# A fused LoRA MLP and quantized linear layer on one core: gate 0 and up 0 taken together, opening transfers reordered, and the adapter products' t made by halves

## Chip, cores and metric

The kernel runs on 1 core of a Trainium2 chip (TensorE, VectorE, ScalarE, GpSimd and the Sync engine, with 16 DMA engines behind the queues that Sync and GpSimd issue to). The metric is device time in microseconds. Before the change the median of 3 runs is 1784.68 us (1784.13 to 1785.88).

## The reference

Two layers, each added to its input. Tokens are 32 sequences of 64 with 1024 features:

```python
# layer 0: MLP with one of 16 adapters (rank 16) for each sequence
gate = x @ W_gate.T + 0.5 * (x @ A_gate[i].T) @ B_gate[i].T    # 1024 -> 2752
up   = x @ W_up.T   + 0.5 * (x @ A_up[i].T)   @ B_up[i].T
act  = silu(gate) * up
x    = x + act @ W_down.T + 0.5 * (act @ A_down[i].T) @ B_down[i].T
# layer 1: weights snapped to a codebook of 32 values, in groups of 128
delta = lora_B @ lora_A * 0.5
norm  = (weight + delta) / exp(scale_log)
w_eff = codebook_value(norm) * exp(scale_log) + delta
x     = x + x @ w_eff.T
```

## The kernel before, in words

**Precision.** Every float32 operand of a matmul is cut in two parts of the reduced format fp32r. ScalarE "rounds" it (hi, a copy, `copy` on line 559), VectorE "splits" it (lo = raw - hi: `split_unit` 764, `split_x` 771, `split_b` 787). TensorE then makes three products, hi*hi, hi*lo, lo*hi (lines 1127 to 1129). Each piece of weight therefore goes DMA, ScalarE, VectorE, TensorE.

**Tiling.** The 2048 tokens form four groups of 512. For each group the first layer is a series of units, each 128x1024 weights (0.5 MB): U_G0 = 0 and U_UP0 = 1 are gate and up of output tile 0, units 2 and 3 hold the adapters' A matrices, unit 4 is gate 1, unit 5 up 1, unit 6 gate 2 and so on, then a mixed unit, three units of A_down and 24 of W_down. A gate, up or down unit is 24 matmuls of 128x512; an A unit is 32 of 128x256. Raw weights have two buffers (`w_raw`, unit c in c % 2), hi and lo four (`w_hi`, `w_lo`, slot c % 4). A raw buffer is free when its unit is split (`load_unit`, line 229).

**Adapters.** The eight sequences of a group have eight adapters. The A units give t = x @ A in PSUM (`t_wide`, line 1202), four pairs of sequences over two units; each result is in parts that are added. `place_gu` on ScalarE (585) and on VectorE (947) adds the three parts, masks, rounds and splits t and copies it to `t_gu`: one chain over all 512 columns once both A units are done. `lora_pair` (1181) then multiplies it with an output tile's B (`b_stack`, three copies of `b_raw`) into the open PSUM tiles of gate and up. B for the pairs comes from a table `bgu_gathered` in DRAM which the Sync queue fills with eight DMAs of 352 KB for each group (`gather_b`, 264); the first B is read from the source directly (line 295). The A_down and B_down tables are filled in the same way (`gather_d`), as are the next group's.

**Second layer's weights.** Between its splits VectorE makes the effective weights in pieces of 256 or 384 columns, 71 steps each (`piece_steps`), of thresholds that `codebook` (line 814) makes once, in 23 small steps. They need the reciprocal of the scales (line 834), which GpSimd stores in DRAM. TensorE's part is `delta` (1161).

**Order of the opening.** Every queue's order is written by hand, with semaphores between. Sync (277 to 305): the indices, gate 0, four parts of x (two tiles each), up 0, then the eight adapter numbers are loaded into registers (283), A unit 0 (four DMAs), the first B (eight of 16 KB), A unit 1, unit 4, two copies of B, four gathers, unit 5, four gathers. ScalarE (627 to 637) and VectorE (791 to 834) follow that order; VectorE has the codebook's steps in three parts between (820 to 826). TensorE (`ffn`, 1186): gate 0, up 0, A 0, A 1, gate 1 (unit 4), lora 0, delta, then up 1 (unit 5), lora 1, gate 2 (unit 6), up 2 (unit 7), lora 2 ... in a loop over four groups. ScalarE's and VectorE's group code starts with the same opening (648 to 660 and 1023 to 1030); the last group is a copy of its own there.

Of the kernel before, what the change touches and what calls it, by code (L numbers as in the profile page):

```python
# [12 lines left out]
P = 128  # L13
# [15 lines left out]
HALF_TG = TG // 2  # L29
UNIT = KT * P  # L30
# [38 lines left out]
def build(nc, x_in, idx_in, code_in, w_in, agu_in, bgu_in, ad_in, bd_in, qw_in, slog_in, qa_in, qb_in,  # L69
          mask_gu_in, out):  # L70
    ctx = ExitStack()
    with ctx:
# [63 lines left out]

        FIRST_PARTS = (slice(0, 2), slice(2, 4), slice(4, 6), slice(6, KT))
# [23 lines left out]
        b_first_loaded = sem("b_first_loaded")  # L161
        b_loaded, q_loaded, q_ab_loaded = sem("b_loaded"), sem("q_loaded"), sem("q_ab_loaded")
# [35 lines left out]
        def a_parts(c):  # L198

            for h, w in enumerate((w_hi, w_lo)):
                tiles = by_tile(w, c % SLOTS)
                hi, lo = tiles[:, :, 0:NARROW], tiles[:, :, NARROW:P]
                if is_ad(c):
                    yield hi, lo, raw_by_tile(c, False)[:, :, h * NARROW:(h + 1) * NARROW]
                else:
                    raw = w_raw[:, c % 2, :].rearrange("p (m b c k) -> p k m b c", m=2, b=2, k=KT)[:, :, :, h, :]
                    yield (hi.rearrange("p k (m c) -> p k m c", m=2), lo.rearrange("p k (m c) -> p k m c", m=2), raw)

# [14 lines left out]
        def _(sp):  # L224
# [39 lines left out]
            def gather_b(g, s, b, one):  # L264
                rows, pair = slice(b % 2 * RANK, b % 2 * RANK + RANK), bass.ds(s * 2 + b // 2, 1)
                sp.dma_start(bgu_g[bass.ds(g, 1), :, rows, pair, :].rearrange("a t k c n -> (a t) (k c) n"),
                             bgu_in[one, :, :, :].rearrange("a t k n -> (a t) k n")).then_inc(b_gathered, 16)
# [24 lines left out]
            load_a_first(0)  # L292
            for b in range(BG):
                rows = slice(b % 2 * RANK, b % 2 * RANK + RANK)
                sp.dma_start(b_raw[rows, b // 2, :],
                             bgu_in[first[b], 0, :, :].rearrange("a r n -> (a r) n")).then_inc(b_first_loaded, 16)
            load_a_first(1)
            load_unit(4, 0, w_in[4 - U_P, :, :])
            wait(b_first_loaded, 16 * BG)
            for c in range(1, 3):  # L300
                sp.dma_start(b_raw[32 * c:32 * c + 32, :, :], b_raw[0:32, :, :]).then_inc(b_loaded, 16)
            for b in range(BG):
# [9 lines left out]
            def ffn(g, last):  # L312
# [3 lines left out]
                def before(c):  # L316

                    if 7 <= c <= 5 + 2 * NT and c % 2 == 1:
# [32 lines left out]
                wait(b_gathered, (g + 1) * (16 * BG))  # L351
                with loop(sp, 2) as i:
                    for k in range(16):
                        if k % 4 == 0:

                            gather_d(g, i, k // 4, adapter(g, i * 4 + k // 4))
                        if k % 4 == 2 and not last:

# [3 lines left out]
                        if k % 2 == 1:  # L362
                            q = i * 8 + (k + 1) // 2
                            load_b(g * LN_B + q,
                                   bgu_g[bass.ds(g, 1), bass.ds(q, 1), :, :, :].rearrange("a t r c n -> (a t r) c n"), 2 * P)
                        load_unit(6 + k, half + i * 8,
                                  w_in[bass.ds(i * 16 + (6 + k - U_P), 1), :, :].rearrange("a p n -> (a p) n"))

                wait(d_gathered, (g + 1) * (2 * 16 * BG))
                for c in range(38, U_FFN):  # L370
# [8 lines left out]
                if not last:  # L379
                    wait(b_gathered, (g + 2) * (16 * BG))  # L380
                    load_b((g + 1) * LN_B, b_source(g + 1, 0), 2 * P)
                    unit(U_FFN + 4)
                    unit(U_FFN + 5)

# [37 lines left out]
            with loop(sp, NG - 1) as g:  # L422
                ffn(g, False)
# [133 lines left out]
        def _(act):  # L557
# [3 lines left out]
            def round_unit(c, half, last=False):  # L561

                act.wait_ge(w_loaded[c % 2], 16 * (half + (c // 2 + 1 + MORE_LOADS)))
# [12 lines left out]
            def round_b(n, width):  # L576
                act.wait_ge(b_loaded, 16 * (3 * n + 2))
# [7 lines left out]
            def place_gu(g):  # L585

                copy(gated[0:NARROW, 1, :].rearrange("r (s n) -> r s n", s=NPAIR),
                     t_wide[NARROW:P, :].rearrange("r (s w n) -> r s w n", s=NPAIR, w=2)[:, :, 0, :]).then_inc(t_lower, 1)
                act.wait_ge(t_masked_s, 2 * g + 1)
                copy(t_rounded[0:NARROW, :], t_masked[0:NARROW, :]).then_inc(t_rounded_s, 1)  # L590
                act.wait_ge(t_rounded_s, 2 * g + 1)
                for c in range(2):
                    for m in range(2):
                        last = copy(t_gu[32 * c:32 * c + 32, m, :, :],
                                    f32(t_rounded[32 * m:32 * m + 32, :]).rearrange("r (s n) -> r s n", s=NPAIR))
                last.then_inc(t_hi_placed, 1)

            def lower_d():
                for h in range(2):
                    copy(gated[0:NARROW, 1, h * HALF_TG:(h + 1) * HALF_TG], td_ps[h][NARROW:P, 0:HALF_TG]).then_inc(t_lower, 1)  # L600

            def place_t(n, rows_in, sets, dst):

                act.wait_ge(t_masked_s, n + 1)
                copy(t_rounded[0:rows_in, :], t_masked[0:rows_in, :]).then_inc(t_rounded_s, 1)
                act.wait_ge(t_rounded_s, n + 1)
# [763 lines left out]
```

## Time and profile before

| | |
|---|---|
| median of 3 runs | 1784.68 us (1784.13 to 1785.88) |
| the profiled execution | 1783.46 us, span of its trace 1781.9 us |
| TensorE busy | 1755.5 us (99%), 8192 matmuls |
| VectorE busy | 1505.7 us (85%) |
| ScalarE, GpSimd busy | 648.3 (36%), 155.6 us (9%) |
| DMA | 288.87 MB, mean 162 GB/s |
| TensorE's share of the chain that ended last | 95% |

The page counts an engine as busy while an instruction runs; PE is TensorE, PEld its weight loads, DVE VectorE, ACT ScalarE, POOL GpSimd, SPq the Sync engine's queue. Matmuls are pipelined and their ends are modelled, so differences of starts tell more than durations. "Idle before" in brackets names what the engine waited for.

### The profile page before, as it was taken

How to read it: one execution, taken by the hardware profiler on the slowest of the kernel's cores; microseconds unless marked ns; L12 is line 12 of the kernel's file. 1: busy time of each engine (PE TensorE's matmuls, PEld its weight loads, DVE VectorE, ACT ScalarE, POOL GpSimd, SP SyncE).
4: the chain of work that ended last, by engine and by line, in shares of the span. 5: the costliest groups of instructions: out<-in, count | busy, mean ns of one | idle time of the engine just before them, and what ended most of it. 6: DMA issues, size and time to landing. Idle time of an engine off the chain costs nothing.

```text
span 1781.9 us, 28161 instructions
## 1 busy us (share of the span) xinstructions
PE 1755.5 (99%) x8192; PEld 1466.2 (82%) x8192; DVE 1505.7 (85%) x2964; ACT 648.3 (36%) x815; POOL 155.6 (9%) x292
## 2 busy tenths in 40 slices
PE   6999999999999999999999999999999999999999
PEld 5788888888888888888888888888888888888887
DVE  5798997988898898987998998987999898896554
ACT  4433334324433334224433344224433343222321
POOL 4000000110000000010000001011000010000000
PEclk9899999999999999999999999999999999999999
DMA  7655543554555544454555545454444445445553
GB/s 213 191 175 180 164 135 132 180 173 130 193 178 170 157 150 146 167 165 149 185 170 174 163 120 179 155 167 146 158 154 144 141 129 182 152 144 193 188 189 101
DMA packets 161520, 288.87 MB, mean 162 GB/s; under 512 B 17938, under 2 KB 99490, under 8 KB 161074
## 3 DMA queue, kind: packets, MB, share of 16 engines
q1 hardware_dynamic: 149010, 256.96, 43.8%
q0 software_dynamic: 12448, 31.33, 7.0%
q14 instruction: 53, 0.43, 0.1%
q8 instruction: 9, 0.15, 0.0%
HBM read 266.91 MB, written 44.11 MB: 175 GB/s over the span
## 4 chain that ended last, share of the span: by engine, by line
PE 95%; DMA 2%; DVE 2%; SPq 1%; issue 1%; ACT 0%; DVEq 0%; ACTq 0%
PE gate_ps L1127 9%; PE gate_ps L1129 9%; PE gate_ps L1128 9%; PE up_ps L1127 8%; PE up_ps L1129 8%; PE up_ps L1128 8%; PE t_wide L1127 6%; PE out_ps L1127 6%; PE t_wide L1129 6%; PE t_wide L1128 6%; PE out_ps L1129 6%; PE out_ps L1128 6%; PE gate_ps L1157 2%; PE up_ps L1157 2%; PE t_wide L1242 1%; PE gate_ps L1242 1%
## 5 line engine op out<-in xcount | busy, mean ns | idle before, releaser
L559 ACT ACTIVATE w_hi<-w_raw 128x1024 fp32r<-128x1024 f32 x320 | 341.9, 1069 | 825.2 <-PE up_ps L1129 242.5
L764 DVE TENSOR_TENSOR w_lo<-w_raw,w_hi 128x1024 fp32r<-128x1024 f32 x300 | 366.7, 1222 | 129.2 <-ACT w_hi L559 125.6
L877 DVE COPY_PREDICATED room<-q_mask,code_ps 128x256 f32<-128x256 uint8 (+1 forms) x840 | 361.2, 480 | 2.9
L1127 PE MATMUL gate_ps<-x_both,w_hi 128*128 128x512 f32 (+1 forms) x712 | 282.8, 397 | 9.0 <-DVE x_both L771 9.0
L1129 PE MATMUL gate_ps<-x_both,w_lo 128*128 128x512 f32 (+1 forms) x712 | 279.4, 392 | 0.0
L1128 PE MATMUL gate_ps<-x_both,w_hi 128*128 128x512 f32 (+1 forms) x712 | 279.0, 392 | 0.0
L871 DVE TENSOR_SCALAR q_mask<-room,thr 128x256 uint8<-128x256 f32 (+1 forms) x840 | 271.8, 365 | 4.1 <-issue 3.4
L1127 PE MATMUL up_ps<-x_both,w_hi 128*128 128x512 f32 x672 | 262.7, 391 | 0.2 <-DVE w_lo L764 0.2
L1129 PE MATMUL up_ps<-x_both,w_lo 128*128 128x512 f32 x672 | 262.3, 390 | 0.0
L1128 PE MATMUL up_ps<-x_both,w_hi 128*128 128x512 f32 x672 | 262.2, 390 | 0.0
L1127 PEld LDWEIGHTS gate_ps<-x_both,w_hi 128*128 128x128 f32 x712 | 135.2, 190 | 35.5 <-DVE x_both L771 9.3
L559 ACT ACTIVATE b_stack<-b_raw 96x1024 fp32r<-96x1024 f32 (+1 forms) x120 | 112.4, 937 | 139.8 <-PE out_ps L1129 71.9
L1129 PEld LDWEIGHTS gate_ps<-x_both,w_lo 128*128 128x128 f32 x712 | 134.5, 189 | 28.4
L1128 PEld LDWEIGHTS gate_ps<-x_both,w_hi 128*128 128x128 f32 x712 | 134.9, 190 | 25.9
L1129 PEld LDWEIGHTS up_ps<-x_both,w_lo 128*128 128x128 f32 x672 | 126.6, 188 | 26.7
L1127 PEld LDWEIGHTS up_ps<-x_both,w_hi 128*128 128x128 f32 x672 | 126.7, 189 | 26.3 <-DVE w_lo L764 0.7
L1128 PEld LDWEIGHTS up_ps<-x_both,w_hi 128*128 128x128 f32 x672 | 126.7, 189 | 25.7
L787 DVE TENSOR_TENSOR b_stack<-b_raw,b_stack 32x1024 fp32r<-32x1024 f32 (+1 forms) x120 | 128.8, 1073 | 13.9 <-ACT b_stack L559 10.5
L1127 PE MATMUL out_ps<-act_both,w_hi 128*128 128x512 f32 x336 | 131.9, 393 | 0.0
L1127 PE MATMUL t_wide<-act_both,w_hi 128*128 128x512 f32 x336 | 131.7, 392 | 0.0
L1129 PE MATMUL t_wide<-act_both,w_lo 128*128 128x512 f32 x336 | 131.0, 390 | 0.0
L1129 PE MATMUL out_ps<-act_both,w_lo 128*128 128x512 f32 x336 | 131.0, 390 | 0.0
(163 smaller groups left out, 2398.7 us busy)
## 6 DMA issues: line engine op xcount, KB each, us to landing
w_raw<-w_in SPq DMA_DIRECT2D x268, 512.0 KB, 3.6
b_raw<-bgu_gathered SPq DMA_DIRECT2D x261, 128.0 KB, 2.5
w_raw<-weff_scratch SPq DMA_DIRECT2D x32, 512.0 KB, 4.1
bgu_gathered<-bgu_in SPq DMA_DIRECT2D x32, 352.0 KB
x_scratch<-x POOLq DMA_DIRECT2D x32, 256.0 KB, 4.0
out<-x SPq DMA_DIRECT2D x31, 256.0 KB, 2.6
ad_gathered<-ad_in SPq DMA_DIRECT2D x32, 192.0 KB
w_raw<-ad_gathered SPq DMA_DIRECT2D x12, 512.0 KB, 3.3
```

The lines of the kernel that those rows point to most:

```text
L559: return nc.scalar.activation(dst, src, ACT.Copy)
L764: done = nc.vector.tensor_tensor(by_tile(w_lo, c % SLOTS), raw_by_tile(c, last), f32(by_tile(w_hi, c % SLOTS)), ALU.subtract)
L787: nc.vector.tensor_tensor(b_stack[rows, :, 0:width], b_raw[rows, :, 0:width], f32(b_stack[rows, :, 0:width]), ALU.subtract).then_inc(b_spl ...
L871: add(lambda: nc.vector.tensor_scalar(q_mask[:, 2 * (i % 3) + chain, 0:width], w, thr[:, first + i + 1:first + i + 2], None, ALU.is_gt), a ...
L877: add(lambda: nc.vector.copy_predicated(target, q_mask[:, 2 * (i % 3) + chain, 0:width], code_of.to_broadcast([P, width])), after=0, befor ...
L1127: mm(out_ap, w_hi_ap, m_hi, start=start, stop=False)
L1128: mm(out_ap, w_hi_ap, m_lo, start=False, stop=False)
L1129: return mm(out_ap, w_lo_ap, m_hi, start=False, stop=stop)
L1157: last = mm(out_tile[:, pair * P:(pair + 1) * P], b_ap[:, pair, :], t_ap[:, pair, :], start=False, stop=stop and pair == NPAIR - 1)
L1242: last = mm(td_ps[h][:, :], w[:, c % SLOTS, tile], act_both[:, t:t + FT + 1:FT, cols], start=t == 0, stop=False)
```

## The change

- `first_units`: in group 0 TensorE takes gate 0 and up 0 in turns of two tiles. Up 0's weights are loaded behind x part 0, rounded and split in two halves.
- 17 matmuls on a zeroed tile (`WARM`) run before them; the zeros come from a memset and one Silu activation.
- Sync: four adapter numbers ahead of A unit 0, four behind; unit 4 goes to a buffer of its own (`w_first`, in `gated`) right behind A 0; A 1 next; the first B and the second B (`b_second`, in `x_raw`) are read directly; units 5 and 6, then gathers of output tiles 2 to 5 alone (`EARLY`), unit 7, and the rest of the gathers among the next eight unit loads. In all groups units 6 and 7 and the second B are loaded ahead of the loop, and the gathers stand behind the loads in it. Group 0 of this queue is written out.
- `opening(g)` on ScalarE and VectorE: the A results of unit 0 are joined, masked, rounded and placed while A unit 1 runs, then those of unit 1. It replaces `place_gu`, and for groups 1 to 3 it stands at the end of the loop body. TensorE's `next_units` likewise, and its last group is a copy.
- `codebook` runs as one block behind split 7; the reciprocal ahead of join 1.

```diff
+WARM = 17
+EARLY = 6
+        w_first = gated[:, :, :].rearrange("p a n -> p (a n)")
+        b_second = x_raw[0:6 * RANK, :, :].rearrange("p a (b n) -> p (a b) n", n=2 * P)
...
 (sync)
             for part, loaded in zip(FIRST_PARTS, x_first_loaded):
                 sp.dma_start(x_staged[:, part, :], x_in[0, :, part, :]).then_inc(loaded, 16)
-            load_unit(U_UP0, None, w_in[1, :, :])
+                if part.start == 0:
+                    load_unit(U_UP0, None, w_in[1, :, :])
             wait(idx_ready, 1)
-            first = [adapter(0, b) for b in range(BG)]
+            first = [adapter(0, b) for b in range(BG // 2)]
...
             load_a_first(0)
+            sp.dma_start(w_first, w_in[4 - U_P, :, :]).then_inc(w_first_loaded, 16)
+            first += [adapter(0, b) for b in range(BG // 2, BG)]
+            load_a_first(1)
...
+            load_b_rows(b_raw, 0, range(BG), b_first_loaded)
+            wait(x_split, FIRST_PARTS[0].stop)
+            load_b_rows(b_second, 1, range(BG // 2), b_second_loaded)
+            wait(b_first_loaded, 16 * BG)
+            copy_b(b_raw, b_loaded)
+            load_unit(5, 0, w_in[5 - U_P, :, :])
+            load_b_rows(b_second, 1, range(BG // 2, BG), b_second_loaded)
+            load_unit(6, 0, w_in[6 - U_P, :, :])
             for b in range(BG):
-                if b == BG // 2:
-                    load_unit(5, 0, w_in[5 - U_P, :, :])
-                gather_b(0, b // 4, b % 4, first[b])
+                if b == 2:
+                    wait(b_second_loaded, 16 * BG)
+                    copy_b(b_second, b_second_copied)
+                if b == 6:
+                    load_unit(7, 0, w_in[7 - U_P, :, :])
+                gather_b(0, b // 4, b % 4, first[b], slice(2, EARLY), b_early_gathered)
...
+                def pairs(i):
                     for k in range(16):
+                        load_unit(8 + k, half + i * 8,
+                                  w_in[bass.ds(i * 16 + (8 + k - U_P), 1), :, :].rearrange("a p n -> (a p) n"))
+                        if k % 2 == 0:
+                            q = i * 8 + (2 + k // 2)
+                            load_b(g * LN_B + q,
+                                   bgu_g[bass.ds(g, 1), bass.ds(q, 1), :, :, :].rearrange("a t r c n -> (a t r) c n"), 2 * P)
+                        if k % 4 == 1:
                             gather_d(g, i, k // 4, adapter(g, i * 4 + k // 4))
+                        if k % 4 == 3 and not last:
+                            gather_a(g + 1, i, k // 4, one)
+                            gather_b(g + 1, i, k // 4, one)
+                        if first_group and i == 0 and k < BG:
+                            gather_b(0, k // 4, k % 4, first[k], slice(EARLY, FT), b_rest_gathered)
...
 (scalar)
+            def opening(g, first=False):
+                done(U_G0)
+                if first:
+                    act.wait_ge(w_first_loaded, 16)
+                    copy(w_hi[:, 0, :], w_first).then_inc(w_rounded, 4)
+                    act.wait_ge(w_split, 5)
+                else:
+                    round_unit(4, half)
+                    round_b(g * LN_B, 2 * P)
+                    done(U_UP0)
+                    round_unit(5, half)
+                lower_gu(g, 0)
+                round_gu(g, 0)
+                lower_gu(g, 1)
+                place_hi(g, 0)
+                round_gu(g, 1)
+                if first:
+                    copy(b_stack[:, :, :], b_raw[:, :, :]).then_inc(b_rounded, 1)
+                place_hi(g, 1)
+                if first:
+                    round_unit(5, half)
+                round_unit(6, half)
+                act.wait_ge(lora_done, g * FT + 1)
...
+                silu_pair(g * FT, 0)
+                round_act(g * FT, 0, act_hi[:, 0:1, :])
+                round_unit(7, half)
...
 (vector)
+            def opening(g, first=False):
+                done(U_G0)
+                if first:
+                    dve.wait_ge(w_rounded, 5)
+                    nc.vector.tensor_tensor(w_lo[:, 0, :], w_first, f32(w_hi[:, 0, :]), ALU.subtract).then_inc(w_split, 1)
+                else:
+                    split_unit(4, base + 4)
+                    split_b(g * LN_B, 2 * P)
+                    split_unit(5, base + 5)
+                join_gu(g, 0)
+                sum_gu(g, 0)
+                if first:
+                    nc.vector.reciprocal(e_recip, e_scale).then_inc(scale_ready, 1)
+                join_gu(g, 1)
+                place_lo(g, 0)
+                sum_gu(g, 1)
+                place_lo(g, 1)
+                if first:
+                    split_b(0, 2 * P)
+                    split_unit(5, base + 5)
+                split_unit(6, base + 6)
+                split_b(g * LN_B + 1, 2 * P, b_second if first else b_raw)
+                product(g * FT, 0)
+                split_act(g * FT, 0, slice(0, 1))
+                split_unit(7, base + 7)
+                if first:
+                    codebook(range(0, len(chain)))
...
 (tensor)
+            def first_units():
+                for at in range(0, KT, 2):
+                    for c, out_ap in ((U_G0, gate_ps[0]), (U_UP0, up_ps[0])):
+                        if c == U_UP0 and at < KT // 2:
+                            pe.wait_ge(up_first_split, 1)
+                        else:
+                            pe.wait_ge(w_split, c + 1)
+                        for k in range(at, at + 2):
+                            pe.wait_ge(x_split, k + 1)
+                            cols = slice(k * P, (k + 1) * P)
+                            last = three(out_ap[:, :], w_hi[:, c, cols], w_lo[:, c, cols], x_hi[:, k, :], x_lo[:, k, :], k == 0)
...
+            pe.wait_ge(zero_rounded, 1)
+            for _ in range(WARM):
+                mm(out_ps[1][:, :], t_rounded[:, 0:P], t_rounded[:, :], start=True, stop=True)
+            first_units()
+            with loop(pe, NG - 1) as g:
+                ffn(g, False)
+            ffn(NG - 1, True)
```

`join_gu` and `sum_gu` are the two adds and the mask of the old `place_gu` over 256 columns; `place_lo` subtracts the rounded t straight into `t_gu` (and for the second half also makes one of ScalarE's four copies per half), `place_hi` are ScalarE's copies.

## Rows read from the trace of the kernel before

**Rows 1.** The page: TensorE's and the other engines' busy time.
```profile
PE 1755.5 (99%) x8192; PEld 1466.2 (82%) x8192; DVE 1505.7 (85%) x2964; ACT 648.3 (36%) x815; POOL 155.6 (9%) x292
```

**Rows 2.** Waits of TensorE, whole span: us in total, times, longest.
```profile
PE gate_ps L1157 <- ACT t_gu L559: 7.1, 4, 4.5
PE gate_ps L1157 <- DVE b_stack L787: 5.2, 4, 4.3
```

**Rows 3.** TensorE in order of time, opening: start, us, instruction [idle before].
```profile
9.03 0.79 PE L1127 MATMUL gate_ps<-x_both,w_hi 128*128 128x512 f32 x1 [9.03 <-DVE x_both L771]
...
17.16 0.50 PE L1127 MATMUL up_ps<-x_both,w_hi 128*128 128x512 f32 x1 [0.22 <-DVE w_lo L764]
...
22.75 1.11 PE L1202 MATMUL t_wide<-x_both,w_hi 128*128 128x256 f32 x8
...
27.08 2.08 PE L1202 MATMUL t_wide<-x_both,w_hi 128*128 128x256 f32 x8 [2.26 <-DVE w_lo L762]
...
30.52 0.39 PE L1127 MATMUL gate_ps<-x_both,w_hi 128*128 128x512 f32 x1
...
40.67 1.11 PE L1157 MATMUL gate_ps<-t_gu,b_stack 96*128 96x128 f32 x4 [4.52 <-ACT t_gu L559]
...
54.99 1.12 PE L1157 MATMUL gate_ps<-t_gu,b_stack 96*128 96x128 f32 x4 [4.31 <-DVE b_stack L787]
...
64.26 0.39 PE L1127 MATMUL up_ps<-x_both,w_hi 128*128 128x512 f32 x1
```

**Rows 4.** TensorE in order of time, the same places in group 1.
```profile
444.42 0.66 PE L1157 MATMUL gate_ps<-t_gu,b_stack 96*128 96x128 f32 x4 [0.89 <-ACT t_gu L559]
...
451.60 0.66 PE L1157 MATMUL gate_ps<-t_gu,b_stack 96*128 96x128 f32 x4 [0.32 <-DVE b_stack L787]
...
458.23 0.39 PE L1127 MATMUL up_ps<-x_both,w_hi 128*128 128x512 f32 x1
```

**Rows 5.** Windows: PE, PEld, DVE, ACT, POOL busy (x), PEclk, DMA, GB/s.
```profile
27.00:30.50 3.50, 3.42 (x16) 3.42 (x17) 2.60 (x5) 1.68 (x2) 0.00 (x0) 0.53 0.81 225
...
43.00:47.00 4.00, 4.00 (x11) 3.13 (x11) 0.00 (x0) 0.00 (x0) 2.07 (x4) 0.50 0.79 251
...
444.00:448.00 4.00, 3.58 (x21) 3.18 (x22) 1.78 (x2) 1.36 (x3) 1.40 (x3) 1.00 0.40 134
```

**Rows 6.** ScalarE in order of time, opening.
```profile
7.62 1.15 ACT L559 ACTIVATE x_both<-room 128x512 fp32r<-128x512 f32 x2 [1.83 <-DMA room<-x_in]
9.61 1.16 ACT L559 ACTIVATE x_both<-room 128x512 fp32r<-128x512 f32 x2 [0.84 <-DMA room<-x_in]
12.20 2.27 ACT L559 ACTIVATE x_both<-room 128x512 fp32r<-128x512 f32 x4 [1.43 <-DMA room<-x_in]
...
16.32 1.25 ACT L559 ACTIVATE w_hi<-w_raw 128x512 fp32r<-128x512 f32 x1 [0.62 <-DMA w_raw<-agu_in]
...
24.94 0.43 ACT L559 ACTIVATE qb_hi<-t_masked 128x256 fp32r<-128x256 f32 x1
...
34.31 1.06 ACT L559 ACTIVATE w_hi<-w_raw 128x1024 fp32r<-128x1024 f32 x1 [5.63 <-DMA w_raw<-w_in]
...
37.99 2.55 ACT L559 ACTIVATE t_gu<-t_rounded 32x512 fp32r<-32x512 f32 x4
```

**Rows 7.** The Sync engine's queue in order of time, opening.
```profile
9.17 2.89 SPq L289 DMA_DIRECT2D w_raw<-agu_in  x4
...
17.76 2.81 SPq L289 DMA_DIRECT2D w_raw<-agu_in  x4
...
22.97 3.82 SPq L266 DMA_DIRECT2D bgu_gathered<-bgu_in  x4
```

**Rows 8.** VectorE in order of time, opening.
```profile
23.32 0.20 DVE L813 COPY code_ps<-code 128x32 f32<-128x32 f32 x1
...
58.47 1.23 DVE L764 TENSOR_TENSOR w_lo<-w_raw,w_hi 128x1024 fp32r<-128x1024 f32 x1 [1.07 <-ACT w_hi L559]
...
64.09 1.22 DVE L787 TENSOR_TENSOR b_stack<-b_raw,b_stack 32x1024 fp32r<-32x1024 f32 x1
```

More of the change, by code:

```diff
@@ L361, in ffn @@
                             gather_b(g + 1, i, k // 4, one)
[L362 to L367, printed above, removed]
+                        if first_group and i == 0 and k < BG:
+                            gather_b(0, k // 4, k % 4, first[k], slice(EARLY, FT), b_rest_gathered)
+                if first_group:
+                    for i in range(2):
+                        pairs(i)
+                else:
+                    with loop(sp, 2) as i:
+                        pairs(i)
                 wait(d_gathered, (g + 1) * (2 * 16 * BG))
-                for c in range(38, U_FFN):
+                for c in range(40, U_FFN):
                     unit(c)
@@ L420, in second @@
                         load(c)
-            with loop(sp, NG - 1) as g:
-                ffn(g, False)
+            ffn(0, False, True)
+            with loop(sp, NG - 2) as g:
+                ffn(g + 1, False)
             ffn(NG - 1, True)
@@ new lines, in round_gu, with place_hi @@
+            def round_gu(g, s):
+                act.wait_ge(t_summed, 11 * g + 3 * s + 3)
+                for m in range(2):
+                    nc.scalar.activation(by_token(t_rounded, s, m), by_token(t_rest, s, m), ACT.Copy,
+                                         scale=mask_gu[0:NARROW, BG // 2 + m:BG // 2 + m + 1]).then_inc(t_rounded_s, 1)
+            def place_hi(g, s):
+                act.wait_ge(t_rounded_s, 5 * g + 2 * s + 2)
+                for c in range(2 - s):
+                    for m in range(2):
+                        last = copy(t_gu[32 * c:32 * c + 32, m, 2 * s:2 * s + 2, :],
+                                    f32(by_pair(t_rounded[32 * m:32 * m + 32, :], s)))
+                last.then_inc(t_hi_placed, 1)
@@ L596, in place_gu @@
[L596 to L606, printed above, removed]
[L607 to L611 removed]
+                    for p in range(2):
+                        source = t_rounded[32 * p:32 * p + 32, :].rearrange("r (s p n) -> r s p n", s=2, p=2)[:, :, p, :]
+                        last = copy(d_dst(slice(32 * c, 32 * c + 32), 0, p), f32(source))
@@ L712, in ffn @@
                             round_ab(g * NPIECE + it + 6, PIECES[(it + 6) % NPIECE][1])
+                if not last:
+                    opening(g + 1)
             def second(g, last):
@@ L819, in _ @@
                 split_x(j, j, slice(j, j + 1), staged=True)
-                if j == KT // 2 - 1:
-                    dve.wait_ge(code_loaded, 16)
-                    codebook(range(0, 6))
-            split_unit(U_UP0, U_UP0)
-            codebook(range(6, 9))
-            split_unit(U_A, U_A)
-            codebook(range(9, len(chain)))
-            split_unit(U_A + 1, U_A + 1)
-            dve.wait_ge(unit_done, U_G0 + 1)
-            split_unit(4, 4)
-            split_ab(0, PIECES[0][1], q_b_first)
-            split_b(0, 2 * P)
-            dve.wait_ge(exp_step, EXP_STEPS)
-            nc.vector.reciprocal(e_recip, e_scale).then_inc(scale_ready, 1)
+                if j + 1 == FIRST_PARTS[0].stop:
+                    for n, half in enumerate(UP0_PARTS):
+                        dve.wait_ge(up_first_rounded, n + 1)
+                        done = nc.vector.tensor_tensor(w_lo[:, U_UP0, half], w_raw[:, U_UP0, half], f32(w_hi[:, U_UP0, half]),
+                                                       ALU.subtract)
+                        done.then_inc(up_first_split if n == 0 else w_split, 1)
+            halves = 0
+            for c in (U_A, U_A + 1):
+                for hi, lo, raw in a_parts(c):
+                    halves += 1
+                    dve.wait_ge(a_first_rounded, halves)
+                    last = nc.vector.tensor_tensor(lo, raw, f32(hi), ALU.subtract)
+                last.then_inc(w_split, 1)
+                if c == U_A:
+                    split_ab(0, PIECES[0][1], q_b_first)
+            dve.wait_ge(q_ab_split, 2)
             def piece_steps(n, width):
```

254 lines of the change are left out of this document (135 added, 119 removed).

## The prediction, on record before the change was run

> **What bounds the kernel now.** I read the engines' busy time first, then the waits of TensorE, TensorE's order of time, the granted clock in windows, and last the other engines' and the DMA queue's order of time. TensorE works for 1755.5 of 1781.9 us [rows 1]: it is the bound, and nothing that leaves its matmuls alone can bring more than the other 26.4 us plus what it loses while its clock is low. Its waits: 9.03 us before the first matmul, 2.26 before the second A unit, 4.52 before the first adapter product (lora pair 0), 4.31 before the second one, and in each later group 1.3 us or less in those last two places together [rows 2 to 4]. So all that is left stands in the first 65 us and at three group boundaries. The rest is packed: from 64.26 us on, group 0 has no wait of TensorE.
>
> The windows show what a wait costs besides itself [rows 5]: after 2.26 us of idle the granted clock of the next 3.5 us is 0.53, after the 4.52 us wait it is 0.50 (1.2 GHz instead of 2.4), while the 0.89 us wait at 443.5 leaves it at 1.00. Priced from the same work at both levels [rows 3, 4]:
> - gate 0 lasts from 9.03 to 16.94 us, 7.91; up 0, the same 24 matmuls, 17.16 to 22.75, 5.59: 2.3 lost.
> - A unit 1 takes 3.44 (27.08 to 30.52), A unit 0 took 2.07 (22.75 to 24.82): 1.4 lost.
> - lora 0, delta and up 5: 10.01 (40.67 to 50.68) against 6.86 in group 1 (444.42 to 451.28): 3.15 lost.
> - lora 1 and gate 6: 9.27 (54.99 to 64.26) against 6.63 (451.60 to 458.23): 2.65 lost.
>
> That is 9.5 us of slow clock beside 11.3 us of idle (0.22, 2.26, 4.52, 4.31) between 9.03 and 64.26. Of these 55.2 us, 34.4 is work at full clock. At the boundary to group 1 the two waits are 0.89 and 0.32 [rows 4]; for all three boundaries the totals leave 7.1 + 5.2 - 4.52 - 4.31 = 3.45 us [rows 2].
>
> **The change, part by part.** The start itself does not move: the first x part lands at 7.62 [rows 6], is rounded, split, and the first matmul comes at 9.03, as now. The zeros (a memset, one 128x512 activation behind the table load, some 3 us in) let TensorE run 17 matmuls from about 3 us: at up 0's pace of 0.23 us (24 in 5.59) they are 3.9 us, and gate 0's loss of about 2.3 comes on top and is paid here: some 6 us, so they end near 9.0, just as the real work comes. Taken: 2.3 us won; bound below: none, if zeros or their timing do not hold the clock; bound above: 2.3.
>
> **Gate 0 and up 0 together.** Up 0's weights take the place of x part 1: they land at 9.61, x part 1 at 12.20 [rows 6]. Up 0's first half is rounded and split by 10.95; TensorE has finished gate 0's first two tiles at 10.4: 0.55 us of wait. Up's two tiles end at 12.3; x part 1 is rounded and split at 13.5 (today's first part takes 1.4 us from landing to TensorE): 1.2 us of wait. Then each part brings 12 matmuls, 2.75 us, while parts come faster: both end near 21.8.
>
> **Transfers.** Five pieces of 0.5 MB land between 7.62 and 16.32 [rows 6], 1.74 us each. A unit 0 is the seventh piece in both versions: 16.3, split by 20. Behind it come unit 4 (to its own buffer, at 18.1) and A unit 1 at 19.8 to 20.3. Today A unit 0 is issued from 9.17 and A unit 1 from 17.76 [rows 7]; the change loads half of the index registers ahead of A 0, so that this starts when its buffer is free (7.1, after the first split) and ends at 10, loads the other half (some 2.5 us, half of what stands ahead of 9.17) and puts the eight small B loads behind A 1, whose issues so end near 15.8. ScalarE rounds it by 22.7, VectorE splits it by 23.8; TensorE, through with A 0 at 23.8, waits 0.1 (bounds 0 and 2.3, today's). Unit 4 is rounded 23.75, split 25.0, before A 1 ends at 25.8. Moved behind: the gathers of 352 KB, of which four are queued today ahead of unit 5 and hold it until 34.31 [rows 6, 7]; in their place stand units 5 and 6, which land by 28 and 30.5, then only 64 KB per adapter, and unit 7. The rest of the gathers, 2 MB, goes out between the next eight unit loads; in that stretch TensorE is six us per unit and a load needs about two, which hides them.
>
> **t by halves.** Today the chain is 32x512 copies, four in 2.55 us [rows 6], behind sums over 64x512. A half costs about 0.42 each, on VectorE too, by the 128x256 activation's 0.43 [rows 6]. VectorE: join 0 from 25.05, sum and mask to 26.8, the reciprocal (a half), join 1 to 28.2, place 0 to 29.05, sum 1 at 29.5, place 1 to 31.6, split of B to 32.85 (1.22, rows 8). ScalarE's side (lower, round, four copies, round, B's rounding of about 1, two copies) ends at 31.95, hidden. Gate 4 runs 25.8 to 31.3, so lora 0 waits 1.6 us, in place of 4.52. Bounds: 0 and 4.5. Up 5 needs unit 5's split, which is late next: ScalarE 33.0, VectorE 34.2, when the delta ends: 0.05.
>
> **Codebook late.** Its 23 tiny steps (0.20 for the last; rows 8) leave the gaps in which they are free today and stand as a block of 4.7 us after split 7, at about 40.3 to 45.0. What is queued behind them: split 8, eight steps of piece 0, split 9, product 1 and split B 2, which today run from 58.47 to 65.31 [rows 8], 6.85 us. So B 2 is ready at 52.0; TensorE, running up 5 to 39.7, lora 1, gate 6 to 46.05 and up 7 to 51.5, asks for it there: 0.5 us of wait (bounds 0 and 3.5, if VectorE is 3 us later than I have it). Today VectorE has 4.5 us in hand at that place: up 7 starts at 64.26 and ends near 69.8. GpSimd's queue moves only forward: it stores the reciprocal 4 us earlier, so that piece 0's data are there. Then it holds the pace as today, VectorE's pair of units being slightly shorter than TensorE's.
>
> **Group boundaries.** With unit 5 split ahead, the first half of t done under A unit 1, and B 1 and unit 7 after it, the chain ends 4.5 us after A 1, inside gate 4's 5.5, and the second B is ready 4 us early: both waits go, 3.45 us. Bounds 0 and 3.45. The copy of TensorE's group code and the Sync queue's unrolled one are costed at nothing: TensorE has no wait at today's loop ends.
>
> **Sum.** Waits left in the opening: 0.55 + 1.2 + 0.1 + 1.6 + 0.05 + 0.5 = 4.0, no slow clock. Saved there 20.8 - 4.0 = 16.8, and half a microsecond for matmul tails that no longer stand open before a wait: 17.3. With 3.45: 20.7. The profiled execution is 1783.46 (span 1781.9), so 1762.8; the median of the runs is 1.2 higher: **1764.0**.
>
> **Rivals.**
> 1. The clock falls all the same. TensorE idles 1.75 of the 3.1 us from 10.4 to 13.5, and again 1.6 at 31.3. For it: 2.26 us were enough at 24.8; against: 0.89 was not, nor 0.32 after it. Price: the 2.3 of the start and the 3.15 of lora 0 and up 5, 5.5 us: 1769.5. The Trainium skill (TensorE: Matmul & The Clock Gate, "What's actually happening") says that the monitor's window runs free of the kernel, so that the same idle may or may not cost the clock; by that rule 1769.5 is what some executions would show, and no row here decides it.
> 2. VectorE gets behind: t's halves take more handovers than I count, or the codebook block lands on the path. The wait at lora 0 is 3 and that before gate 8 is 2.5: 1767.5.
> 3. Only the opening gains and the boundaries keep their waits, as another wait (unit 6's split, place 1) steps in: 1767.5.
> 4. Slower. In all four groups the Sync queue now issues a unit's load first and the gathers behind it, with B loads between. If these delayed the unit loads, TensorE, which needs one per 5.9 us, would wait at each: with some 180 units the 20.7 us are eaten at 0.12 us each, and at 0.2 us each the kernel stands at 1764 + 36 = 1800. Against it: a load waits for the same split as today, and stands at the same place among the B loads, one gather earlier. And a late transfer makes TensorE wait nowhere behind the opening today.
>
> **Chances.** My forecast 0.52, the clock 0.18, VectorE late 0.14, boundaries without gain 0.10, slower 0.03, gain eaten to nothing 0.03. Low end: all waits in the opening at zero, 24.3 + 0.5: 1760, taken as 1759. High end: rival 1 with VectorE late too, 1772. Two tenths of a per cent, 3.6 us, is about what a measurement here can tell from no change; all cases but the last two are faster by more.
>
> **What would show it.** Right: TensorE busy from about 3 us, gate_ps and up_ps in turns from 9.0, the second A unit without a wait near 23.8, lora 0 at about 33, lora 1 with no wait, up 7 starting near 46.5 instead of 64.26, a clock of 1.00 in every window, no TensorE wait at 444, 838 and 1232 less 17. Wrong: a granted clock of 0.5 behind 12 us or behind lora 0, a wait of over 2 us before lora 0 or lora 2, unit 5 or 7 landing after their ScalarE turn, a TensorE wait for w_lo inside a group.

## The result, and the profile after

The changed kernel takes 1773.47 us (median of 4 runs, 1771.94 to 1775.11) against 1785.28 for the kernel before in the same comparison (4 runs, 1784.13 to 1786.1): ratio 0.9934, with a 95% interval of 0.9917 to 0.9952. That is faster by 11.8 us, and 9.5 above the 1764.0 of the forecast, outside its range. The profiled execution took 1772.06 us, its span is 1770.5 (before: 1783.46 and 1781.9).

The waits of TensorE over the whole span of the changed kernel come first (us in total, times, longest):

```profile
PE gate_ps L1280 <- DVE b_stack L881: 7.4, 5, 4.2
PE out_ps L1438 <- ACT t_rounded L687: 2.9, 1, 2.9
PE up_ps L1250 <- DVE w_lo L917: 1.0, 1, 1.0
PE gate_ps L1250 <- DVE x_both L865: 0.8, 1, 0.8
```

Against [rows 2] the line of the t half (`t_gu`) is gone, and the line of the B split (`b_stack`) has grown from 5.2 to 7.4 us. The list has no places; those are in TensorE's order of time:

```profile
2.93 6.24 PE L1438 MATMUL out_ps<-t_rounded 128*128 128x512 f32 x17 [2.93 <-ACT t_rounded L687]
9.01 0.39 PE L1250 MATMUL gate_ps<-x_both,w_hi 128*128 128x512 f32 x1
...
11.54 0.50 PE L1250 MATMUL up_ps<-x_both,w_hi 128*128 128x512 f32 x1 [1.00 <-DVE w_lo L917]
...
13.95 0.47 PE L1250 MATMUL gate_ps<-x_both,w_hi 128*128 128x512 f32 x1 [0.75 <-DVE x_both L865]
...
22.23 1.11 PE L1341 MATMUL t_wide<-x_both,w_hi 128*128 128x256 f32 x8
...
26.07 0.40 PE L1250 MATMUL gate_ps<-x_both,w_hi 128*128 128x512 f32 x1
...
32.19 0.66 PE L1280 MATMUL gate_ps<-t_gu,b_stack 96*128 96x128 f32 x4 [0.50 <-DVE b_stack L881]
...
39.45 0.66 PE L1280 MATMUL gate_ps<-t_gu,b_stack 96*128 96x128 f32 x4 [0.19 <-DVE b_stack L881]
...
45.94 0.39 PE L1250 MATMUL up_ps<-x_both,w_hi 128*128 128x512 f32 x1
...
55.70 1.11 PE L1280 MATMUL gate_ps<-t_gu,b_stack 96*128 96x128 f32 x4 [4.16 <-DVE b_stack L881]
...
65.14 0.39 PE L1250 MATMUL up_ps<-x_both,w_hi 128*128 128x512 f32 x1
...
452.26 0.66 PE L1280 MATMUL gate_ps<-t_gu,b_stack 96*128 96x128 f32 x4 [1.27 <-DVE b_stack L881]
...
845.85 0.66 PE L1280 MATMUL gate_ps<-t_gu,b_stack 96*128 96x128 f32 x4 [1.24 <-DVE b_stack L881]
```

Up 7 starts at 45.94 instead of 64.26 [rows 3]: 18.3 us ahead, where 18.2 was forecast (46.05). Then this lead is given back in two kinds of place, each time before the third adapter product of a group (lora 2): 4.16 us in group 0, and 1.27 and 1.24 in groups 1 and 2. Group 3 has no such wait. The first is followed by a slow stretch, and so is the third; the second is not. Windows of the changed kernel (columns as in [rows 5]):

```profile
54.00:58.00 4.00, 2.30 (x10) 2.21 (x10) 3.94 (x9) 1.58 (x2) 0.00 (x0) 0.65 0.45 133
58.00:62.00 4.00, 4.00 (x11) 3.13 (x10) 4.00 (x12) 0.45 (x1) 0.00 (x0) 0.50 0.68 239
...
452.00:456.00 4.00, 3.74 (x20) 3.26 (x21) 3.97 (x12) 0.68 (x1) 0.00 (x0) 1.00 0.51 148
...
848.00:852.00 4.00, 4.00 (x14) 3.17 (x13) 4.00 (x11) 0.65 (x1) 0.00 (x0) 0.69 0.62 195
```

Lora 2 and gate 8 take 65.14 - 55.70 = 9.44 us; the same work at full clock, lora 1 and gate 6 of [rows 4], takes 6.63: 2.8 lost.

**Why lora 2 of group 0 waits.** VectorE's order of time from 38 us, cut to the turns that matter (19 more codebook steps lie between 43.91 and 47.95: the block has 21 steps, not the 23 counted before the run):

```profile
38.17 1.22 DVE L881 TENSOR_TENSOR b_stack<-room,b_stack 32x1024 fp32r<-32x1024 f32 x1 [3.56 <-ACT b_stack L615]
...
42.76 1.23 DVE L858 TENSOR_TENSOR w_lo<-w_raw,w_hi 128x1024 fp32r<-128x1024 f32 x1 [1.26 <-ACT w_hi L615]
43.91 0.17 DVE L887 TENSOR_SCALAR small<-code 128x32 f32<-128x32 f32 x1
...
47.95 0.19 DVE L907 COPY code_ps<-code 128x32 f32<-128x32 f32 x1
48.80 1.22 DVE L858 TENSOR_TENSOR w_lo<-w_raw,w_hi 128x1024 fp32r<-128x1024 f32 x1 [0.66 <-DVE code_ps L907]
...
54.43 1.21 DVE L881 TENSOR_TENSOR b_stack<-b_raw,b_stack 32x1024 fp32r<-32x1024 f32 x1
```

Split 7 stands at 42.76, where the forecast had it near 39, and from there on all is close to the forecast: a codebook block of 4.2 us (forecast: 4.7), then 48.80 to 55.64 for split 8 to split B 2, 6.84 us (forecast: 6.85), and lora 2 at 55.70. What is late stands ahead of it. ScalarE, which rounds what VectorE splits, shows what it hung on:

```profile
37.08 1.06 ACT L615 ACTIVATE b_stack<-room 96x1024 fp32r<-96x1024 f32 x1 [3.91 <-DMA room<-room]
...
41.67 1.06 ACT L615 ACTIVATE w_hi<-w_raw 128x1024 fp32r<-128x1024 f32 x1 [0.90 <-DMA w_raw<-w_in]
```

The second B's copies hold ScalarE until 37.08 (3.91 us), and with it VectorE (3.56 us at 38.17). Unit 7 is 0.90 late again. Both are put in their queue late, as the Sync queue shows; the four gathers of 3.19 us stand ahead of unit 7:

```profile
31.29 1.35 SPq L331 DMA_DIRECT2D room<-room  x2
32.82 3.19 SPq L291 DMA_DIRECT2D bgu_gathered<-bgu_in  x4
36.12 0.39 SPq L258 DMA_DIRECT2D w_raw<-w_in  x1
```

In those 3.56 us VectorE had room for most of the codebook's 4.2. It ran after split 7 instead, while lora 2's operands were queued behind it.

**Why lora 2 of groups 1 and 2 waits.** ScalarE's order of time in group 1:

```profile
437.16 1.04 ACT L615 ACTIVATE w_hi<-w_raw 128x1024 fp32r<-128x1024 f32 x1
444.34 2.01 ACT L615 ACTIVATE w_hi<-w_raw 128x1024 fp32r<-128x1024 f32 x2 [6.14 <-issue]
```

Between rounding units 7 and 8 it stands still for 6.14 us, and the trace names no releaser ("issue"). In group 2 it is 6.03 us; in group 3 there is none. The place is the end of ScalarE's loop body: `opening(g + 1)` now ends it, so the jump back stands behind `round_unit(7)`. From group 2 to 3 the code falls out of the loop, with no jump. The queues of the stretch 436 to 446 us contain five instruction packets (two in the same stretch of e2 below, which has no such gap):

```profile
q14 instruction: 5, 0.04, 1.3%
```

That ScalarE waits for these packets is argued, not shown: the runs below show that the idle time is the jump's, not what it waits for. The kernel before jumps back too, but just ahead of rounding unit 4, where ScalarE waited for gate 0 anyway. Its row, with the table load that comes first there:

```profile
428.91 1.28 ACT L559 ACT_TABLE_LOAD   x1 [3.27 <-PE gate_ps L1129]
```

### The profile page after: what moved, and what is told of

It reads as the page before. It is cut to its first block, busy times and chain, and to the rows that moved or that the text cites. A ratio compares the mean times of both kernels' runs of the same rounds, so it can differ in the third digit from the quotient of the medians.

```text
span 1770.5 us, 27948 instructions
## 1 busy us (share of the span) xinstructions
PE 1755.9 (99%) x8209; PEld 1466.9 (83%) x8209; DVE 1508.5 (85%) x2994; ACT 644.4 (36%) x835; POOL 157.1 (9%) x292
## 4 chain that ended last, share of the span: by engine, by line
PE 95%; issue 1%; SPq 1%; DVE 1%; DMA 0%; ACT 0%; DVEq 0%; ACTq 0%
PE gate_ps L1250 9%; PE gate_ps L1251 9%; PE gate_ps L1252 9%; PE up_ps L1250 8%; PE up_ps L1252 8%; PE up_ps L1251 8%; PE t_wide L1250 6%; PE out_ps L1250 6%; PE t_wide L1252 6%; PE t_wide L1251 6%; PE out_ps L1252 6%; PE out_ps L1251 6%; PE up_ps L1280 2%; PE gate_ps L1280 2%; PE t_wide L1381 1%
```

## Theory, rivals and experiments

My theory: (a) the codebook block at the wrong side of the late second B costs most of the 4.16 us and its slow clock, some 6 us together; (b) ScalarE's jump back, at its new place, costs the 1.27 and 1.24 us. Rivals: the transfers alone make lora 2 late, so that moving the codebook is worth nothing; the 6 us of ScalarE are a wait for a transfer that the trace doesn't name, and stay when the loop goes. The times below are medians of 4 runs; the kernel before, on the same chips, had medians of 1785.57 (e1 to e4), 1785.61 (e5 to e8) and 1785.07 (e9 to e12).

**e1: the codebook block into the gap before the second B's split.**

```diff
                 split_unit(6, base + 6)
+                if first:
+                    dve.wait_ge(code_loaded, 16)
+                    codebook(range(0, len(chain)))
                 split_b(g * LN_B + 1, 2 * P, b_second if first else b_raw)
                 product(g * FT, 0)
                 split_act(g * FT, 0, slice(0, 1))
                 split_unit(7, base + 7)
-                if first:
-                    dve.wait_ge(code_loaded, 16)
-                    codebook(range(0, len(chain)))
```

> The codebook's 23 steps move from behind split 7 to between split 6 and the split of B 1, where VectorE of the changed kernel idles 3.56 us (34.6 to 38.2) for B 1's copies. Theory A (the block is what makes B 2 late at lora 2 of group 0): split 8 starts near 45.4 instead of 48.8, the wait before lora 2 falls from 4.16 to 0 to 0.8 us, its slow clock (2.65 us) goes, lora 1 waits 0.6 us longer: 5 to 6 us less than the changed kernel, span near 1765. Theory B (unit 7's and 8's late transfers set VectorE's pace there, whatever it does between): split 8 stays at 48 or later, the wait stays near 4, the time within 1 us.

Measured: 1769.03 (1767.24 to 1769.8), ratio 0.9904 [0.9888, 0.9921]: 4.4 less than the changed kernel. Its TensorE row at lora 2, and ScalarE's row for unit 9:

```profile
54.03 0.66 PE L1280 MATMUL gate_ps<-t_gu,b_stack 96*128 96x128 f32 x4 [1.64 <-DVE b_stack L881]
```
```profile
49.82 1.06 ACT L615 ACTIVATE w_hi<-w_raw 128x1024 fp32r<-128x1024 f32 x1 [4.15 <-DMA w_raw<-w_in]
```

The wait falls from 4.16 to 1.64 and no slow stretch follows it (5 to 6 us less was expected; in the profiles lora 3 starts 4.6 earlier, 65.94 against 70.58, and 1.75 of that are lost again at group 1, behind whose wait the clock fell here). Split 8 starts at 45.70 instead of 48.80. What is left is a transfer: unit 9 is issued behind the Sync queue's wait for the early gathers, at 45.80. So (a) holds for where VectorE stands, and the rival for the last 1.6 us; how much of the wait goes depends on when that transfer lands, as e6, which has the same group 0, shows.

**e2: ScalarE's loop over the groups written out** (no jump back; the rest as in the changed kernel).

```diff
-            with loop(act, NG - 1) as g:
+            for g in range(NG - 1):
                 ffn(g, False)
```

> ScalarE's group loop is written out, so that nothing jumps back behind the rounding of unit 7. Theory A (the 6.14 and 6.03 us that ScalarE stands still behind it in groups 1 and 2, for no semaphore, are the fetch of its instructions after the jump back): they fall to what the load of unit 8 leaves, under 1 us, and TensorE's waits of 1.27 and 1.24 us before lora 2 of groups 1 and 2 go, or shrink to what VectorE's own jump costs; 2.5 to 4.2 us less (the second wait also took the clock down, 1.7 us), span 1766 to 1768. Theory B (unit 8's or 9's transfer is late there): they stay as they are, same time.

Measured: 1767.76 (1765.74 to 1768.38), 0.9898 [0.9881, 0.9914]: 5.7 less. ScalarE at the same place, and TensorE's waits for B, of which the three left are all in group 0:

```profile
437.71 2.00 ACT L615 ACTIVATE w_hi<-w_raw 128x1024 fp32r<-128x1024 f32 x2
443.68 1.06 ACT L615 ACTIVATE w_hi<-w_raw 128x1024 fp32r<-128x1024 f32 x1 [3.97 <-DMA w_raw<-w_in]
```
```profile
PE gate_ps L1280 <- DVE b_stack L881: 5.6, 3, 4.1
```

Units 7 and 8 are rounded back to back; the 6.14 us were the jump's, and no transfer's. (b) holds.

**e3: the loops of ScalarE and VectorE turned**, so that both jump back at the old place. Group 0 is written out by this, so each jumps once, between groups 1 and 2, and not twice.

```diff
-                if not last:
-                    opening(g + 1)
...
-            with loop(act, NG - 1) as g:
-                ffn(g, False)
+            ffn(0, False)
+            with loop(act, NG - 2) as g:
+                opening(g + 1)
+                ffn(g + 1, False)
+            opening(NG - 1)
             ffn(NG - 1, True)
```

> Group 0 is written out on ScalarE and VectorE and the loop turned, so that both jump back ahead of the next group's opening, where they wait for gate 0 anyway, as in the kernel before. Theory A (the price is the place of the jump): the two waits of 1.27 and 1.24 us before lora 2 go, span 1766 to 1768. If VectorE's own jump was costly too, this gains more than writing out ScalarE's alone. Theory B (transfers): same time as the changed kernel.

Measured: 1772.21 (1771.25 to 1773.4), 0.9924 [0.9907, 0.994]: hardly a gain. The 1.27 and 1.24 us are gone, but now VectorE stands before split 4 of group 2, which ScalarE had rounded by 812.6, and TensorE waits for t:

```profile
818.29 1.23 DVE L859 TENSOR_TENSOR w_lo<-w_raw,w_hi 128x1024 fp32r<-128x1024 f32 x1 [2.68 <-ACT w_hi L615]
```
```profile
PE gate_ps L1282 <- DVE t_gu L1059: 2.2, 1, 2.2
```

The gap is gone in e11, which turns ScalarE's loop alone. So VectorE's jump costs too, and its time is tight there: two engines with the same loop have their slack at different places.

**e4: e1 and e3 together.**

> Codebook in the gap and both loops turned. If the two are the whole of what fell short they add up: 8 to 10 us less than the changed kernel, a span of 1761 to 1763, near the time that was forecast. If one only hides behind the other, less than the sum.

Measured: 1770.57 (1767.34 to 1772.91), 0.9921 [0.9904, 0.9937]. Missed: lora 2 of group 0 waits 1.61, but VectorE's jump makes lora 0 of group 2 (at 822.93) wait 2.43, with a clock of 0.58 from 824 to 828 us.

**e5: no zeros** (`WARM = 0`).

> The changed kernel without its 17 matmuls on zeros. Theory (zeros raise the clock like data; without them gate 0's and up 0's first matmuls run at 1.2 GHz): the first ten or so take 0.43 us each, 1.5 to 2.3 us more at A unit 0 and at the end; less if the two waits (1.0 and 0.75 us) soak it up. Rival (the zeros win nothing, because the start was not bound by the clock): no change.

Measured: 1772.05 (1770.61 to 1772.66), 0.9925 [0.9908, 0.9941]: not slower. Its TensorE from the first matmul:

```profile
8.90 0.76 PE L1250 MATMUL gate_ps<-x_both,w_hi 128*128 128x512 f32 x1 [8.90 <-DVE x_both L865]
9.46 0.63 PE L1251 MATMUL gate_ps<-x_both,w_hi 128*128 128x512 f32 x1
9.89 0.63 PE L1252 MATMUL gate_ps<-x_both,w_lo 128*128 128x512 f32 x1
...
11.71 0.79 PE L1250 MATMUL up_ps<-x_both,w_hi 128*128 128x512 f32 x1
...
14.43 0.51 PE L1250 MATMUL gate_ps<-x_both,w_hi 128*128 128x512 f32 x1
```

The first twelve matmuls run at 0.43 us each instead of 0.23, but they fill just the time in which the changed kernel waits for up 0 (1.00) and x part 1 (0.75). Gate 0's third tile starts at 14.43 against 13.95, and lora 0 at 32.68 against 32.19.

**e6: e1 and e2 together.**

> Codebook in the gap and ScalarE's group loop written out (VectorE's loop left as the change has it). The two waits are apart in time and in cause, so the gains of the two single edits (4.4 and 5.7 us) should add up to about 10: near 1763 us, with one wait of some 1.6 us left before lora 2 of group 0 and none at the group boundaries.

Measured: 1768.12 (1766.76 to 1769.05), 0.9901 [0.9885, 0.9918]. Missed. The groups have no waits, but lora 2 of group 0 waits 3.34 us and is slow again:

```profile
51.62 1.06 ACT L615 ACTIVATE w_hi<-w_raw 128x1024 fp32r<-128x1024 f32 x1 [5.19 <-DMA w_raw<-w_in]
```

Unit 9, issued at 46.44, lands 5.2 us later; in e1, issued at 45.80, it was there after 4.0. With VectorE out of the way the transfer is the last to come, and it scatters. The codebook's move alone thus took 0.8 (here) to 2.5 us (e1, e4) off the wait of 4.16; the rest needs the loads' order as well.

**e7: e6 with the two loads ahead**: unit 7 right behind the second B's copies, ahead of four early gathers; unit 9 ahead of the wait for the early gathers.

```diff
                 if b == 2:
                     wait(b_second_loaded, 16 * BG)
                     copy_b(b_second, b_second_copied)
-                if b == 6:
                     load_unit(7, 0, w_in[7 - U_P, :, :])
...
                     for k in range(16):
-                        load_unit(8 + k, half + i * 8,
-                                  w_in[bass.ds(i * 16 + (8 + k - U_P), 1), :, :].rearrange("a p n -> (a p) n"))
+                        start = first_group and i == 0
+                        for j in {0: (0, 1), 1: ()}.get(k, (k,)) if start else (k,):
+                            load_unit(8 + j, half + i * 8,
+                                      w_in[bass.ds(i * 16 + (8 + j - U_P), 1), :, :].rearrange("a p n -> (a p) n"))
```

> As the sum, and the Sync queue issues unit 7 ahead of four gathers and unit 9 ahead of its wait for the gathered table. Theory (what is left before lora 2 of group 0, 1.63 us with the codebook in the gap, is unit 9's transfer: its issue at 45.8 stands behind the wait for the early gathers, and it lands at 49.8 while VectorE idles 1.3 us): the wait falls to under 0.5 us, 1 to 3 us less than the sum. If B 2's or the piece's data set the time instead, no change, or a new wait because B 2 now comes later.

Measured: **1762.84** (1762.06 to 1765.96), 0.988 [0.9863, 0.9896]. TensorE's row at lora 2, the clock behind it, and ScalarE's largest wait ahead of it:

```profile
53.51 0.67 PE L1281 MATMUL gate_ps<-t_gu,b_stack 96*128 96x128 f32 x4 [1.30 <-DVE b_stack L882]
```
```profile
54.00:58.00 4.00, 4.00 (x22) 3.36 (x22) 4.00 (x12) 1.06 (x1) 0.00 (x0) 1.00 0.81 246
```
```profile
45.51 1.06 ACT L616 ACTIVATE w_hi<-w_raw 128x1024 fp32r<-128x1024 f32 x1 [3.10 <-DMA w_raw<-w_in]
```

That is 1.2 below the forecast's 1764.0, with three corrections: the codebook's place, the loads' order, no jump behind unit 7. TensorE's waits behind the first matmul are 4.6 us together (4.0 was forecast), and the clock is 1.00 in this profile.

**e8: gate 0 whole, then up 0** (the rest of the opening as in the changed kernel).

```diff
-                for at in range(0, KT, 2):
-                    for c, out_ap in ((U_G0, gate_ps[0]), (U_UP0, up_ps[0])):
+                for c, out_ap in ((U_G0, gate_ps[0]), (U_UP0, up_ps[0])):
+                    for at in range(0, KT, 2):
```

> The changed kernel, but TensorE takes all of gate 0 and then all of up 0, with the loads in the changed order. The taking in turns fills the time in which x part 1 is on its way: without it TensorE waits from 10.4 to 13.9 us for x part 1, and A unit 0 starts at about 23.6 instead of 22.2; 1.3 us more, and up to 3.5 if that wait takes the clock down. If turns do not matter (something behind sets lora 0): under 0.5 us.

Measured: 1774.4 (1773.37 to 1774.91), 0.9939 [0.9922, 0.9955]: 0.9 above the changed kernel in the medians, within the spread of the runs of both, and 1.9 in the profiled executions. TensorE now waits 3.44 us for x part 1, the granted clock is 0.60 from 14 to 18 us, and lora 0 comes 3.2 later (35.38). Three rows, in order of time:

```profile
14.22 0.47 PE L1250 MATMUL gate_ps<-x_both,w_hi 128*128 128x512 f32 x1 [3.44 <-DVE x_both L865]
...
1212.06 1.11 PE L1341 MATMUL t_wide<-x_both,w_hi 128*128 128x256 f32 x8
...
1616.89 0.47 PE L1250 MATMUL t_wide<-x_both,w_hi 128*128 128x512 f32 x1 [1.71 <-DVE x L1109]
```

Lora 2 waits 4.17 as before, for TensorE's delay moves all that hangs on it. But the 3.2 us don't reach the end. From lora 2 to lora 3 this profile takes 13.5 us in group 0 (the changed kernel's 14.9) and 11.9 in group 2 (13.5), as less of its time is at the low clock, and group 3's A unit 0 starts at 1212.06 against 1211.89: 0.2 of the 3.2 are left. The 1.9 at the end come from the wait of 1.71 us in the second layer, which the changed kernel doesn't have. So the turns are worth 3.2 us at lora 0; that they are worth anything at the end isn't shown.

**e9: e7, and unit 8's load ahead of the last four early gathers** as well.

> As e7_sum_loads, and unit 8's load stands ahead of the last four early gathers. In e7 it was issued behind eight gathers at about 43.7 and ScalarE idled 3.1 us for it, VectorE 2.9. Theory (the order in the Sync queue is what is left of the wait before lora 2 of group 0, 1.3 us): unit 8 is split by 43.8 instead of 47.8, the wait goes to 0, up to 1.3 us less than e7 (1762.8). If B 2, whose table then fills later, is next, some of it comes back.

Measured: 1763.84 (1762.57 to 1764.51), 0.9879 [0.9862, 0.9897]: the same as e7. Lora 2 has no wait, but lora 1 now waits 1.55 (e7: 0.94) with a clock of 0.57 from 41 to 45 us behind it, and one wait of 1.43 appears at 1607.47, for VectorE's sum of x in the second layer. Such a wait, 0.4 to 1.7 us long, is also in the profiles of e1, e3, e6, e8 and e11, and in none of the others; what sets it stays open.

**e10: e9 without zeros.**

> e9 without the zeros. In the changed kernel itself they won nothing, since VectorE's lateness at lora 2 swallowed half a microsecond and the waits for up 0 and x part 1 the rest. Theory (nothing but those two waits swallows it): 0.3 to 0.6 us more than e9, as lora 0 came 0.49 us later there. If the two waits are not what swallows it, but the lateness behind: up to 2.3 us more.

Measured: 1762.17 (1761.1 to 1765.41), 0.9877 [0.9859, 0.9895]. Lora 0 starts at 32.34 against 32.22 in e9. The zeros are worth nothing that the times show here either.

**e11: only ScalarE's loop turned** (e3's edit on one engine).

> The changed kernel with ScalarE's loop turned alone, so that its jump back is ahead of the next opening; VectorE's stays where the change has it. In e3 (both turned) VectorE stood still for 2.7 us behind its own jump, on the path of t, and lora 0 of group 2 waited 2.2 us. Theory (each engine pays some microseconds of standing still for its jump, and what counts is where): no waits at the group boundaries, as with ScalarE written out, and 1767 to 1769 us. If code written out were the point: 1770 or more.

Measured: 1769.37 (1767.57 to 1769.68), 0.9913 [0.9896, 0.9931]: 4.1 less than the changed kernel, with the loop kept, and no wait of TensorE at a group boundary. Group 0 is written out here too, so ScalarE jumps back once, between groups 1 and 2, ahead of unit 4. There it waits for gate 0, and units 7 and 8 behind it stand together:

```profile
809.29 1.06 ACT L615 ACTIVATE w_hi<-w_raw 128x1024 fp32r<-128x1024 f32 x1 [3.17 <-PE gate_ps L1253]
...
828.48 1.99 ACT L615 ACTIVATE w_hi<-w_raw 128x1024 fp32r<-128x1024 f32 x2
```

Without any jump (e2) the same idle time is 3.15 us, at 810.62: this jump costs nothing. The loss is one of place: behind unit 7 a jump cost TensorE 1.2 to 1.3 us, and more through the clock; ahead of unit 4, nothing. It also shows that the 6 us are no fixed price of a jump, for they would not fit into 3.17 us of idle time; what sets their length stays open.

**e12: e9 with the first eight codebook steps around up 0's split**, the other thirteen in the gap.

> e9 with four of the codebook's steps ahead of up 0's split and four behind it, and the other fifteen in the gap behind split 6. There the whole block (4.2 us) outlasts the gap (3.6 us) and costs lora 1 about 0.7 us of wait. Theory: the wait before lora 1 falls from 0.9 to 0.2 us, 0.5 to 0.8 us less than e9. Against it: the early steps may hold up up 0's split (0.3 us).

Measured: 1764.24 (1763.73 to 1765.95), 0.9887 [0.987, 0.9905]. Missed: lora 1 waits 1.66, with a clock of 0.66 from 42 to 46 us. Not the codebook but the second B's copies set that wait:

```profile
38.87 1.06 ACT L618 ACTIVATE b_stack<-room 96x1024 fp32r<-96x1024 f32 x1 [5.34 <-DMA room<-room]
```

## Why the prediction missed, point by point

- **The opening up to up 7: right as a whole, from terms that were off both ways.** The waits were 1.00 (forecast 0.55), 0.75 (1.2), none (0.1), 0.50 (1.6), none (0.05); 0.19 before lora 1, where none was forecast. Up 7 began at 45.94, and 46.05 was forecast (the forecast's own terms, 31.3 + 1.6, then 6.86 and 6.63, add up to 46.4).
- **The zeros' 2.3 us: won, but mostly spent again in waits.** Real matmuls ran at full pace at once, as forecast; without zeros (e5, e10) the end is no later. The forecast had 1.75 us of waits behind the first tiles (measured: 1.00 + 0.75), into which a slower gate 0 fits. The sum is not wrong by this, as it took those waits off; but what the zeros bring is not 2.3 but 2.3 less 1.75, some 0.5, which is what lora 0 lost in e5, and within the scatter of the end.
- **"Codebook late", the wait before lora 2: the step that failed most.** I put split 7 at some 39 us and took 0.5 (bounds 0 and 3.5); it was 4.16, with 2.8 us of slow clock on top. What is queued behind the block was sized rightly, and the block half a microsecond too long (4.7; it was 4.2, for 21 steps). What I missed was ahead: the second B's copies are issued at 31.29 and in use at 37.08, so that VectorE idled 3.56 us right before the block. I had written that transfers behind unit 6 are small, and gave them no due time. e1 (1.64 left), e6 (3.34) and e7 (1.30, no slow clock) show both halves, the block's place and the loads' order. That earlier copies of the second B would have done as well was not tried.
- **"Both waits go" at the group boundaries, 3.45 us: half right.** The old two went. Two new ones came before lora 2, 2.5 us, and in group 2 the clock fell too (lora 2 to lora 3 took 13.5 us; 11.82 before): 1.7. This is rival 3 in its form, though the wait is neither of the two that I named. I looked at TensorE's loop ends alone; the loop end that the change moved on the path is ScalarE's (e2, e11).
- **The sum.** The lead over the kernel before, read from the start of lora 3 in each group, is 10.9 us in group 0 (81.52 - 70.58; the forecast had 17.3 for the opening), 11.3 in group 1 (475.49 - 464.18), 10.2 in group 2 (869.53 - 859.35), 11.7 in group 3 (1263.09 - 1251.43) and 11.4 at the end. With 1.15 forecast for each boundary, 6.4 us are missing in group 0 (the wait's 3.7 and the clock's 2.8), 0.8 in group 1 and 2.3 in group 2; group 3 brings 0.3 more than forecast, and 0.3 go in the second layer. Together that is some 9.3, by which the span missed the forecast (1770.5 - 1761.2). The range's high end, 1772, was also put below its own rivals 1 and 2 together, 1764 + 5.5 + 3.5 = 1773.
- **Rival 1, the clock, came true at another place.** It did not fall behind the waits at 11.5, 14 and 32 us, where I had priced it, but behind lora 2. The granted clock in windows that follow a wait at the boundaries: 1.00 behind 1.27 us and 0.69 behind 1.24 in the changed kernel; 0.65 behind both of e1's waits of 1.37 and 1.44 us; 1.00 behind e8's 1.37. The window behind 1.37 us, first in e1 and then in e8:

```profile
448.00:452.00 4.00, 4.00 (x17) 3.36 (x17) 4.00 (x11) 0.16 (x1) 0.00 (x0) 0.65 0.67 193
```
```profile
848.00:852.00 4.00, 4.00 (x22) 3.39 (x21) 4.00 (x12) 0.00 (x0) 0.00 (x0) 1.00 0.70 194
```

The Trainium skill (TensorE: Matmul & The Clock Gate, "What's actually happening") says that the monitor's window runs free of the kernel. The traces agree, as waits of 1.37 us before lora 2 ended with a slow stretch in e1 and without one in e8. It would fit the 3.2 us between the lowest and highest run of the changed kernel, for which I have no second profile; that is not shown.
- **Rival 2** (VectorE late) had the right engine before lora 2, and 2.5 us there for the 4.16 measured, but not the wait at lora 0. **Rival 4** (slower) did not show: no wait of TensorE for `w_lo` inside a group.

## What to carry to other kernels

Price a piece of work that is moved by the gap it leaves and the gap it gets: find the idle time of that engine that no other work fills, ask which transfer ends it, and follow that transfer to its place in its queue. Where a loop's body is turned or extended, ask of every engine in the loop, not of the bound one alone, what it does at the jump back: it belongs where that engine waits anyway. And a loss of pace right before a wait for data costs nothing as far as it fits into the wait (12 slow matmuls in e5: 0.5 us at lora 0, none at the end).

## What I had not expected of the hardware

- A jump back in ScalarE's long loop body left it idle for 6.14 and 6.03 us (e2: none without the jump); ahead of unit 4 the same jump added nothing to the 3.2 us that it waits there (e11). VectorE's cost 2.68 us at the worst place seen (e3).
- A 0.5 MB load took 3.2 us from its issue in the quiet stretch 436 to 446 us, and 4.0 (e1), 5.2 (e6), 6.3 (e2, unit 9, from 45.92 to 52.23) and 5.5 (unit 7, from 36.12 to 41.67) among the row gathers of the opening. A load that is due there has to be issued over 6 us ahead, by these.
- In e5 the clock column reads 1.00 from 8 to 16 us, while 512-column matmuls follow each other at 0.43 us, the pace that they have elsewhere at 0.50. At the start of an execution the pace of the matmuls, not the column, tells the level.
